# A two-layer graph attention block and a small FFN: the second-layer output stage normalises after its matmul, and weight preparation runs beside the table look-up

**Profiler page.** How to read it: one execution, slowest core, us unless ns; L and a number is a source line. 1 busy time by engine, 2 the same in 40 slices (tenths; PEclk the granted TensorE clock), 3 DMA queues, 4 the chain that set the end, 5 groups by cost and what they waited for, 6 DMA issues and landing times. The chain is left out here.

```text
span 3904.0 us, 68088 instructions
## 1 busy us (share of the span) xinstructions
PE 3554.0 (91%) x22134; PEld 2141.1 (55%) x22135; DVE 2408.2 (62%) x5452; ACT 1570.3 (40%) x2596; POOL 755.1 (19%) x1374
## 2 busy tenths in 40 slices
PE   6823799999999999999999999999999995499898
PEld 3501465566566556556556655655655654356565
DVE  7798656546546555555654654655565527699998
ACT  6611534434434433433443443343343325144444
POOL 1374200001000000000000000000000000366765
PEclk8957999999999999999999999999999998699999
DMA  9720111111121111111112112111111100487876
GB/s 246 162 81 19 50 43 50 40 57 41 38 59 38 43 50 42 44 46 42 52 41 55 40 39 59 38 43 51 42 44 46 58 13 7 132 240 234 239 231 208
DMA packets 146226, 302.61 MB, mean 78 GB/s; under 512 B 83696, under 2 KB 83775, under 8 KB 141711
## 3 DMA queue, kind: packets, MB, share of 16 engines
q1 hardware_dynamic: 117531, 205.18, 18.3%
q0 software_dynamic: 27168, 92.72, 8.7%
q10 hardware_dynamic: 1175, 0.07, 0.0%
HBM read 260.43 MB, written 93.94 MB: 91 GB/s over the span
## 5 line engine op out<-in xcount | busy, mean ns | idle before, releaser
L1667 PE MATMUL lay_pm<-w,lay_gh 128*128 128x512 f16 x2560 | 903.4, 378 | 0.0
L1633 PE MATMUL lay_pm<-lay_zh,w1h 128*128 128x500 f16 x1920 | 717.8, 374 | 3.7 <-issue 3.5
L1635 PE MATMUL lay_pm<-lay_zh,w1l 128*128 128x500 f16 x1920 | 717.9, 374 | 0.0
L1634 PE MATMUL lay_pm<-lay_zl,w1h 128*128 128x500 f16 x1920 | 717.8, 374 | 0.0
L1668 PE MATMUL lay_pm<-w,lay_gh 128*128 128x258 f16 x2560 | 699.4, 273 | 0.0
L1279 POOL DMA_INDIRECT lay_raw<-in_x_dram,lay_idx x190 | 196.4, 1033 | 2463.7 <-PE lay_pz L1599 1588.0
L1541 ACT ACTIVATE lay_ex<-lay_pm,b1c,scale 128x500 f32<-128x500 f32 x320 | 245.4, 767 | 807.1 <-PE lay_pm L1635 807.1
L1667 PE MATMUL lay_pm<-w,lay_gl 128*128 128x512 f16 x1280 | 483.9, 378 | 0.0
L1532 ACT ACTIVATE lay_rows_hi<-lay_raw,lay_bias,lay_scale 128x768 f16<-128x768 f32 x190 | 194.8, 1025 | 620.9 <-DMA lay_raw<-in_x_dram,lay_idx 620.9
L1440 DVE TENSOR_SCALAR lay_ex<-lay_ex,scale 128x500 f32<-128x500 f32 x320 | 153.8, 481 | 460.5 <-ACT lay_ex L1541 458.1
L1667 PEld LDWEIGHTS lay_pm<-w,lay_gh 128*128 128x128 f16 x2560 | 250.7, 98 | 281.4
(11 more groups left out here) (354 smaller groups left out, 5576.6 us busy)
## 6 DMA issues: line engine op xcount, KB each, us to landing
x<-in_x_dram SPq DMA_DIRECT2D x20, 1500.0 KB
out_x<-x SPq DMA_DIRECT2D x100, 288.0 KB
out_own<-h SPq DMA_DIRECT2D x100, 288.0 KB
out_dram<-out_x SPq DMA_DIRECT2D x100, 288.0 KB
lgt_x<-in_x_dram SPq DMA_DIRECT2D x20, 1344.0 KB
h<-lay_h SPq DMA_DIRECT2D x80, 336.0 KB
w<-in_L_gnn_W_dram SPq DMA_DIRECT2D x6, 1024.0 KB, 19.1
sm_wraw<-in_L_gnn_W_dram SPq DMA_DIRECT2D x16, 384.0 KB, 9.9
```

The costliest lines, as they stand in the source:

```text
L1633: pe.matmul(o, c.w1h[:, d, cols], zh[:, d, h], start=(d == 0), stop=False)
L1634: pe.matmul(o, c.w1h[:, d, cols], zl[:, d, h], start=False, stop=False)
L1635: ins = pe.matmul(o, c.w1l[:, d, cols], zh[:, d, h], start=False, stop=(d == DC - 1))
L1667: pe.matmul(oa[:], x[:, k, nodes], wt[:, k, 0:512], **go)
```

**Timings so far.**

| | value |
|---|---|
| median of 3 runs | 3900.06 us (3895.18 to 3907.32) |
| the profiled execution | 3905.75 us, span 3904.0 us |
| 3560 to 3700 us (output stage): busy of 140 us | PE 128.13, DVE 130.70, ACT 67.75, POOL 97.96 |
| the same stretch: clock, DMA share, GB/s | 0.98, 0.81, 234 |
| 225 to 262 us (first softmax): busy of 37 us | DVE 32.29, POOL 29.99, PE 1.92 |
| DVE adds the node's own row (L2087), in 3560 to 3890 us | 62 times, mean 1015 ns |
| DVE products for the attention columns (L691) | 32 times, mean 955 ns |
| DVE largest value over the second weights (L695) | once, 13020 ns |
| DVE low parts of the second weights (L699) | 4 times, mean 3432 ns |
| POOL steps of the deviation, means in ns: L1965, 1966, 1967, 1968, 1969, 1970, 1973, 1974 | 395, 749, 271, 207, 220, 217, 196, 220 |

**Computes.**

```python
# x: (10000, 768) float32; src, dst: 10000 edges, sorted by dst, plus one self loop per node
def _layernorm(x, axis=-1, eps=1e-05):
    m = jnp.mean(x, axis=axis, keepdims=True)
    v = jnp.var(x, axis=axis, keepdims=True)
    return (x - m) / jnp.sqrt(v + eps)
...
        h = _gat_layer(x, src, dst, W1, a1_src, a1_dst, b1, HEADS, HID, True)   # 768 -> 4 x 512
        h = jax.nn.elu(h)
        out = _gat_layer(h, src, dst, W2, a2_src, a2_dst, b2, 1, OUT_DIM, False)  # 2048 -> 768
...
        h = jnp.einsum('bte,he->bth', x, W0) + b0      # 768 -> 96
        h = new_gelu(h)
        out = jnp.einsum('bth,eh->bte', h, W1) + b1    # 96 -> 768
...
    x = x + _L0_gnn_ref(_layernorm(x, axis=-1), edge_index, ...)
    x = x + _L0_ffn_ref(_layernorm(x, axis=-1)[None], ...)[0]
```

**Change tried.** In the output stage the raw rows x are transposed and multiplied with an FFN matrix whose rows were centred beforehand, so the mean needs no subtraction. The hidden layer now lies with nodes on partitions, and a 97th column of the matrix yields the (scaled, negative) mean. ACT copies the hidden layer to SBUF, squares x with that mean as bias and sums the squares: this is the variance. POOL's steps use it one iteration later than before; DVE then scales and adds the bias in one instruction (`u`). ACT squares u, and after the gelu PE transposes `g` back, ACT copies it, and PE runs the last layer one iteration later. In the first softmax the weight products are spread over the look-up's chunks, the largest value is replaced by sums of squares on ACT, and the low parts come after the look-up.

```diff
+            if more:
+                more.beside_vector(dve, j)          # in the look-up's chunk loop (DVE)
...
-            if more:
-                more.vector(dve)
-            match.vector(dve)
+            match.vector(dve, more)
+            if more:
+                more.rest(dve)
...
 POOL
-                t, at, there, ok = tile_at(grp, j, 0)
+                t, at, there, ok = tile_at(grp, j, -1)
...
-                    nw.link(nc.gpsimd.tensor_tensor(rstd[:, b], corr[:, b], rough_.broadcast_to([OT, 2]), ALU.mult))
-                    nc.gpsimd.tensor_tensor(shift[:, b:b + 1], mv[:, b, 0:1], rstd[:, b, 1:2], ALU.mult).then_inc(norm_ready, 1)
+                    nc.gpsimd.tensor_tensor(rstd[:, b:b + 1], sq_, rough_, ALU.mult).then_inc(norm_ready, 1)
...
 DVE
                     nc.vector.tensor_tensor(x[:, at], x[:, at], pa[0:OT, 0:D], ALU.add).then_inc(x2_ready, 1)
-                    dve.wait_ge(x2_ready, t + 1)
-                    for half in range(2):
-                        lc.put(nc.vector.bn_stats(stats[:, b, half], x[:, at, half * (D // 2):(half + 1) * (D // 2)]))
...
-                    nc.vector.bn_aggr(mv[:, b], stats[:, b].rearrange("p a b -> p (a b)")).then_inc(ve_ready, 1)
+                tg, ag, _, okg = tile_at(grp, j, -3)
+                if okg:
+
+                    dve.wait_ge(u2_ready, tg + 1)
+                    nc.vector.scalar_tensor_tensor(out=u2[:, ag % 2], in0=u2[:, ag % 2], scalar=1.0, in1=u[:, ag % 2],
+                                                   op0=ALU.add, op1=ALU.mult).then_inc(t_ready, 1)
...
+                tu, au, _, oku = tile_at(grp, j, -2)
+                if oku:
+
+                    dve.wait_ge(norm_ready, tu + 1)
+                    dve.wait_ge(hs_ready, tu + 1)
...
+                    nc.vector.scalar_tensor_tensor(out=u[:, au % 2], in0=hs[:, au % 2, 0:F], scalar=rstd[:, au % 2:au % 2 + 1],
+                                                   in1=b0[:], op0=ALU.mult, op1=ALU.add).then_inc(u_ready, 1)
...
-                tf, af, _, okf = tile_at(grp, j, -4)
+                tf, af, _, okf = tile_at(grp, j, -5)
...
 ACT
-                t, at, _, ok = tile_at(grp, j, -1)
+                t, at, _, ok = tile_at(grp, j, 0)
...
+                    nc.scalar.activation(gt[0:F, a_t % 2], pt[0:F, 1, 3 * 128:3 * 128 + OT], ACT.Copy).then_inc(gt_ready, 1)
+                th_, ah_, _, okh = tile_at(grp, j, -1)
                 if okh:
...
+                    nc.scalar.activation(hs[:, hb], hid[:], ACT.Copy).then_inc(hs_ready, 1)
+                    act.wait_ge(hs_ready, th_ + 1)
...
+                    nc.scalar.activation(squares[:], x[:, ah_], ACT.Square, bias=hs[:, hb, F:F + 1], scale=1.0 / float(np.sqrt(D)),
+                                         accum_out=var[:, hb:hb + 1]).then_inc(ve_ready, 1)
+                tu, au, _, oku = tile_at(grp, j, -2)
+                if oku:
+                    act.wait_ge(u_ready, tu + 1)
+                    nc.scalar.activation(u2[:, au % 2], u[:, au % 2], ACT.Square, scale=CUBE).then_inc(u2_ready, 1)
...
 PE
+                    pe.transpose(pt[0:F, 1, 3 * 128:3 * 128 + OT], g[:, a_t % 2], c.ident[0:OT, 0:OT]).then_inc(gt_turned, 1)
                 if ok:
-                    pe.wait_ge(xn_ready, t + 1)
...
+                    pe.wait_ge(x2_ready, t + 1)
                     for k in range(DC):
-                        ins = pe.transpose(pt[:, k // 3, 128 * (k % 3):128 * (k % 3) + OT], xn[:, at % 2, 128 * k:128 * k + 128],
+                        ins = pe.transpose(pt[:, k // 3, 128 * (k % 3):128 * (k % 3) + OT], x[:, at, 128 * k:128 * k + 128],
                                            c.ident[0:OT, 0:OT])
...
-                        ins = pe.matmul(hid[:], w0[:, k], xt[:, at % 2, k], start=(k == 0), stop=(k == DC - 1))
+                        ins = pe.matmul(hid[:], xt[:, ah_ % 2, k], w0[:, k], start=(k == 0), stop=(k == DC - 1))
```

More of the change, by code:

```diff
@@ L661 @@
 class SecondWeights:
+    FIRST_SQUARE = 2
+    TOP_AT, TURN_AFTER, MIDDLE_AT, BROADCAST_AFTER, END_AT = 40, 10, 46, 11, 52
+    FIRST_HIGH = 14
     def __init__(self, nc, c, io, m):
@@ L671, in __init__ @@
         self.junk = c.w2l[:].rearrange("p k n -> p (k n)").bitcast(F32)[:, 0:2 * D].rearrange("p (n d) -> p n d", n=2)
+        self.squares = m.sb("squares", [128, KC])
         self.bank = m.ps("bank", [128, 512])
@@ L674, in __init__ @@
         self.w2_in = [m.sem(f"w2_in{k}") for k in range(KC)]
-        self.a_in, self.steps, self.hi, self.lo = (m.sem(n) for n in ("a_in", "steps", "hi", "lo"))
+        self.a_in, self.products, self.squared, self.steps, self.hi, self.lo = (m.sem(n) for n in (
+            "a_in", "products", "squared", "steps", "hi", "lo"))
     def sync(self, sp):
@@ L681, in sync, with beside_vector, rest @@
             sp.dma_start(self.w2[:, k, 0:D], self.io["W2"][128 * k:128 * k + 128, :]).then_inc(self.w2_in[k], 16)
-    def vector(self, dve):
+    def beside_vector(self, dve, j):
         nc, c = self.nc, self.c
[L685 to L688, removed]
+        if j == 0:
+            self.ch = Chain(dve, self.steps)
+            self.pc = Chain(dve, self.products)
+            self.pc.put(nc.vector.memset(self.w2[:, :, D + 2:W2C], 0.0))
+            dve.wait_ge(self.a_in, 32)
+        if j % 2 == 1 and j // 2 < KC:
+            k = j // 2
+            self.pc.wait()
             dve.wait_ge(self.w2_in[k], 16)
             for n in range(2):
-                ch.put(nc.vector.tensor_tensor_reduce(
+                self.pc.put(nc.vector.tensor_tensor_reduce(
                     out=self.junk[:, n], in0=self.w2[:, k, 0:D], in1=self.a2[:, n], scale=1.0, scalar=0.0,
                     op0=ALU.mult, op1=ALU.add, accum_out=self.w2[:, k, D + n:D + n + 1]))
-            ch.wait()
-        ch.link(nc.vector.tensor_reduce(c.top[:, 1:2], self.raw[:], AX.X, ALU.max, apply_absolute_value=True))
-        self.scales.vector(dve, ch)
+        if j == self.TOP_AT:
+            dve.wait_ge(self.squared, KC)
+            self.ch.link(nc.vector.tensor_reduce(c.top[:, 1:2], self.squares[:], AX.X, ALU.add))
+            self.scales.begin()
+        if j == self.MIDDLE_AT:
+            self.scales.middle(dve, self.ch)
+        if j == self.END_AT:
+            self.scales.end(dve, self.ch, squared=1)
+    def rest(self, dve):
+        nc, c, ch = self.nc, self.c, self.ch
+        self.pc.wait()
         for i, hi, lo, raw in part_pieces(*self.flat, self.raw[:]):
@@ L706, in vector, with beside_scalar, high, beside_tensor @@
         ch.link(nc.vector.tensor_scalar(c.b1s[:], c.b1[:], c.scale[:, 2:3], None, ALU.mult))
-    def scalar(self, act):
-        act.wait_ge(self.scales.scale_ready, 1)
[L710 to L714, removed]
+    def beside_scalar(self, act, i):
+        nc = self.nc
+        if i >= self.FIRST_SQUARE:
+            for k in range(2 * (i - self.FIRST_SQUARE), min(2 * (i - self.FIRST_SQUARE) + 2, KC)):
+                act.wait_ge(self.products, 2 * k + 3)
+                nc.scalar.activation(self.c.w2h[:, k], self.w2[:, k], ACT.Square, accum_out=self.squares[:, k:k + 1])\
+                    .then_inc(self.squared, 1)
+        if i == self.FIRST_HIGH:
+            self.high(act, 0)
+    def high(self, act, n):
+        act.wait_ge(self.scales.scale_ready, 1)
+        for i, hi, _, raw in part_pieces(*self.flat, self.raw[:]):
+            if i == n:
+                self.nc.scalar.activation(hi, raw, ACT.Copy, scale=self.c.scale[:, 1:2]).then_inc(self.hi, 1)
+    def beside_tensor(self, pe, i):
+        if i == self.TURN_AFTER:
+            self.scales.turn(pe)
+        if i == self.BROADCAST_AFTER:
+            self.scales.broadcast(pe)
 LOWS = 128
@@ L800, in prepare, with vector @@
         nc.vector.tensor_copy(self.tab[:, 2], self.left[:, 1]).then_inc(self.tab_ready, 1)
-    def vector(self, dve):
+    def vector(self, dve, more=None):
         nc, of = self.nc, self.together
@@ L831, in vector, with scalar @@
         dve.wait_ge(self.sums, len(self.chunks) // of)
-    def scalar(self, act):
+    def scalar(self, act, more=None):
         nc = self.nc
@@ L851, in scalar @@
             one_hot(i)
+            if more:
+                more.beside_scalar(act, i)
     def turn(self, pe):
@@ L863, in turn, with tensor @@
         ins.then_inc(self.tab_turned, 1)
-    def tensor(self, pe):
+    def tensor(self, pe, more=None):
         pe.wait_ge(self.lows_ready, 1)
@@ L893, in tensor @@
                 look(i - 1)
+                if more:
+                    more.beside_tensor(pe, i - 1)
         look(len(self.items) - 1)
@@ L1050, in _ @@
         def _(act):
+            match.scalar(act, more)
             if more:
-                more.scalar(act)
-            match.scalar(act)
+                for n in range(1, PIECES):
+                    more.high(act, n)
             act.wait_ge(shifted, 1)
@@ L1065, in _ @@
             match.turn(pe)
-            if more:
-                more.tensor(pe)
```

(131 more changed lines are left out.)

15 lines of the change are left out of this document (4 added, 11 removed).

**Outcome.** Change in run time: +5.2%.

The changed kernel takes 4096.47 us (median of 4 runs, 4091.15 to 4106.69), the kernel before beside it 3897.62 us (4 runs, 3886.38 to 3907.32): ratio 1.0515, 95% interval 1.0495 to 1.0535, so it is slower by about 199 us. The profiled executions span 4089.4 and 3904.0 us. The aggregation of the first tile starts at 3365.4 us against 3370.5 us before, so the output stage alone took the time: 724.0 us against 533.5.

The account below looks back on a forecast made before the run. The prediction took a circle of in-order waits through DVE, PE, ACT and POOL as the bound: 11.1 us for two tiles, 5.55 against 5.16 each, costing 25 to 45 us over 100 tiles, plus 2 for drain: 3936 us (80% 3868 to 3975).

Parts of the forecast that it names:

- The step that named one circle: Output stage: waits from DVE's scaling over PE, ACT and POOL back to DVE take 11.1 us for two tiles, 5.55 a tile.
- DVE's own stretch: Output stage: DVE finishes its iteration (small ones 0.55, own row 0.93, x + po 0.87) and adds pa, 0.94; 3.3 us in all.
- a term of nothing: Output stage: no time of its own between DVE's add of pa and PE's next aggregation; all handovers together 0.3 us.
- PE's stretch: Output stage: PE's aggregation, transposes and hidden layer take 3.07 us, plus 0.13 for the new transpose.
- ACT, POOL and the handovers: Output stage: ACT's copy and squares 1.6 us with waits, POOL's seven steps 2.7 with gaps, handovers 0.3.
- a sum of busy times: Output stage: POOL's seven steps counted as 2.26 us by their means, 2.7 with gaps.
- That DVE would be relieved: Output stage: statistics (about 1.0 and 0.2 us) leave DVE, a scaling of about 0.25 joins; DVE alone needs near 4.2 us.
- The step that found no gain in the first softmax: First softmax: DVE loses the 13 us reduction but already waits 2.45 us for POOL's gathers; gain nothing, give or take 4 us.

**Why the prediction was wrong.**

The forecast was 3936 us, slower; it came out slower, at 4096.47 us, outside the range of 3868 to 3975 us. It looked for one circle of waits and sized it too small; a second circle, through a queue that it never looked at, costs most of the loss when it stands alone in the kernel before, and there is a third. Three edits were tried on the changed kernel, each loosening one circle: loads of x and of the own rows three tiles ahead instead of four, the scaling `u` at the end of DVE's iteration, and gathers three tiles ahead instead of two.

- **Main cause: the iterations of the output stage are tied into circles of waits, and the one that by itself costs most of the loss is SP's queue. The forecast put it at nothing.** The change finishes a tile one iteration later and stores it as tile j-5 instead of j-4. The ring of ten x buffers stayed, and the load of tile j+4 reuses the buffer of tile j-6, whose store is now the last store issued: SP waits for it to land in every tile, 115.5 us in 280 (39 times 3.0 us), and a turn of the queue takes 5.4 to 5.75 us before the loads of the slots, about 6.5 with them by an estimate from the queue's rows. Moving that one store by one iteration in the otherwise untouched kernel before took it to 4053.27 us, 150 of the 199 us. In the changed kernel with scaling last and gathers three ahead the wait kept the time at 4066.35 us; with the loads three ahead too it took 3951.27 us. With the loads three ahead alone it took 4067.38 us, only 29 us less than without, because the other two circles hold the pace then.
- **The step that named one circle, from DVE's scaling over PE, the squares and POOL back to DVE, was right in kind, and its sum was too low.** With loads and gathers three ahead and this circle left, the kernel took 4009.57 us; with the scaling moved to the end of DVE's iteration, 3951.27 us, so it is worth 58 us there. The forecast summed 11.1 us for two tiles, 5.55 a tile; where this circle was left alone its turns took 12.45 us, and a tile 6.27 us (51 tiles in 320 us). Two terms were short. DVE's own stretch was put at 3.3 us and took 4.0. Its sum let PE go straight from DVE's add of pa to the next tile's aggregation, a term of nothing, but PE's last layer stands in between and waits for DVE's add of po (67.5 us, 44 times, in those 320 us): 1.1 us on average. PE's stretch took 3.4 us for 3.2; ACT, POOL and the handovers took 0.7 us less than summed.
- **The forecast counted POOL as a sum of busy times and left out what POOL issues: a third circle.** The gather of tile j+2 stands behind the deviation of tile j-2. Before the change, what stood ahead of a gather needed only DVE's statistics; now it needs the hidden layer. With scaling and loads loosened, but not the gathers, the kernel took 4215.79 us, 8.42 us a tile, and PE waited 100.9 us in 320 for gathered rows; with gathers one tile further ahead, 3951.27 us and 5.0 us of such waits. Those 265 us are not its price in the changed kernel: moving the scaling last made this circle longer (4067.38 to 4215.79 us with the loads three ahead). In the changed kernel itself it is mostly hidden behind the others: gathers three ahead alone gave 14 us.
- **That DVE would be relieved was right, and it bought no time.** DVE's busy time in 320 us fell from 292.81 us for 62 tiles to 180.52 us for 46, 3.9 us a tile where the forecast had near 4.2. The Trainium skill, Perfetto Trace Analysis, section "Identifying the Most-Contended Engine", advises to optimize the engine with the highest occupancy first; in these traces DVE was that engine, but the change that relieved it also lengthened the circles, and the measurement decides.
- **PE's clock fell with its idle time.** PE idles in the circles, and its granted clock in those 320 us goes from 0.95 to 0.85 (0.80 in the slowest kernel, 0.96 with all three circles loosened), so that part of PE's work runs at 1.2 instead of 2.4 GHz: in the slowest kernel, two aggregation matmuls after 5.34 us of idleness took 2.00 us, the next two 1.02 us. Where such matmuls stand in a circle they lengthen it; the forecast took all of PE's stretch at the full clock. What the clock alone costs was not separated.
- **The step that found no gain in the first softmax missed its bracket by a little.** POOL's gathers end that part: from the first to the last issue they took 144.5 us before (196.9 to 341.4) and 137.8 us after (189.2 to 327.0), a gain of 6.7 us for a forecast of 0, give or take 4; DVE, done much earlier, waits 9.83 us for them. The output stage starts 5.1 us earlier (3365.4 for 3370.5 us).

In the changed kernel the circles hold the pace together, so loosening one alone gave between 29 us less and 20 us more, and only all three together gave 145 us. About 56 us over the kernel before (3895.47 us beside it) remain. In the kernel with all three edits DVE waits 68.3 us in 320 for the own rows, whose loads are issued one tile later than before, since a tile keeps its x buffer one iteration longer; that this wait is all of the rest was not tried.

**What to carry to other kernels.**

When a change deepens a software pipeline by a stage, count again, for every ring of buffers, how many iterations lie between the store of a slot and the load that reuses it, and for every prefetch what now stands ahead of it in its engine's order: in this kernel, one iteration less between a store and a load cost 150 us with no computation changed. Write down each circle of in-order waits with its length divided by the iterations that it spans, the queue of the DMA issuer too, before taking work off the busiest engine. When circles of like length overlap, single edits show almost nothing, and an edit that loosens one can lengthen another; put one back into a version with all of them loosened to see that each is real, and do not take its cost there for its share of the whole.

**What the runs showed of the hardware that was not expected.**

- A store of 100 rows of 3 KB kept the next load waiting 3.0 us on average (115.5 us, 39 times) and up to 4.8 us, in a stage in which the DMA engines were only 59% busy.
- The sum of squares on ACT has a second instruction of its own, the read of the accumulator, 186 ns each (39 times, 7.3 us).
- With DVE's weight products spread over the look-up, POOL's gather issues nearby were shorter: the median issue of the source gathers was 1567 ns before and 997 ns after (19 each). Which DVE instructions lengthened them before was not separated.
